# One gather semaphore, one weighing instruction and one wait per block in an edge-attention loop

### What is the reference?

```python
q = (h @ Wq + bq).reshape(n, HD, HEADS) * scaling      # n = 12500, 8 heads of 32
k = (h @ Wk + bk).reshape(n, HD, HEADS)
v = (h @ Wv + bv).reshape(n, HD, HEADS)
s = jnp.einsum('edh,edh->eh', q[rows], k[cols])        # one score per edge and head
m = jax.ops.segment_max(s, rows, num_segments=n)
e = jnp.exp(s - m[rows])
z = jax.ops.segment_sum(e, rows, num_segments=n)
attn = e / z[rows]
out = jax.ops.segment_sum(attn[:, None, :] * v[cols], rows, num_segments=n)
```

### What does the change do?

All 14 gathers of a buffer count on one semaphore, and `product(i, 0)` waits for all of them, while the wait in `product(i, 2)` goes. `weigh` is one instruction over 14 tiles in place of one over 8 and one over 6. `add_tiles` waits once, for that instruction, and then adds all 14 tiles.

```diff
-HALVES = (range(0, 8), range(8, 14))
...
-        kv_in = [[sem(f"kv_in{u}_{half}") for half in range(2)] for u in range(RING)]
+        kv_in = [sem(f"kv_in{u}") for u in range(RING)]
...
                 wait(pool, agg_done, i - 2)
                 pool.nop(nofuse=True)
-                for half in range(2):
-                    for t in HALVES[half]:
-                        pool.indirect_dma_start(
-                            out=kv[u][:, t, 0:2 * D], out_offset=None, in_=kv_rows,
-                            in_offset=bass.IndirectOffsetOnAxis(ap=src_idx[:, i, t:t + 1],
-                                                                axis=0)).then_inc(kv_in[u][half], 16)
+                for t in range(B):
+                    pool.indirect_dma_start(
+                        out=kv[u][:, t, 0:2 * D], out_offset=None, in_=kv_rows,
+                        in_offset=bass.IndirectOffsetOnAxis(ap=src_idx[:, i, t:t + 1], axis=0)).then_inc(kv_in[u], 16)
...
                 if g == 0:
-                    dve.wait_ge(kv_in[u][0], 16 * len(HALVES[0]) * (i // RING + 1))
-                if g == 2:
-                    dve.wait_ge(kv_in[u][1], 16 * len(HALVES[1]) * (i // RING + 1))
+                    dve.wait_ge(kv_in[u], 16 * B * (i // RING + 1))
...
                 dve.wait_ge(exp_got, i + 1)
-                for part in HALVES:
-                    rows = slice(part[0], part[-1] + 1)
-                    v = kv[u][:, rows, D:2 * D].rearrange("p t (d h) -> p t d h", h=H)
-                    e = e_ps[:, :, rows].rearrange("p h t -> p t h").unsqueeze(2).broadcast_to([P, len(part), HD, H])
-                    nc.vector.tensor_tensor(v, v, e, ALU.mult).then_inc(ev_got, 1)
+                v = kv[u][:, :, D:2 * D].rearrange("p t (d h) -> p t d h", h=H)
+                e = e_ps.rearrange("p h t -> p t h").unsqueeze(2).broadcast_to([P, B, HD, H])
+                nc.vector.tensor_tensor(v, v, e, ALU.mult).then_inc(ev_got, 1)
...
-            def add_tiles(i, half):
+            def add_tiles(i):
                 u = i % RING
-                if half == 0:
-                    pe.wait_ge(hot_got, i + 1)
-                pe.wait_ge(ev_got, 2 * i + half + 1)
-                for t in HALVES[half]:
+                pe.wait_ge(hot_got, i + 1)
+                pe.wait_ge(ev_got, i + 1)
+                for t in range(B):
                     last = nc.tensor.matmul(sum_ps[:, :], onehot[i % 2][:, t, :], kv[u][:, t, D:ROW], start=t == 0,
                                             stop=t == B - 1 and i == 0)
-                if half == 0:
-                    return
                 if i > 0:
...
                 if i > 0:
-                    add_tiles(i - 1, 0)
-                    add_tiles(i - 1, 1)
+                    add_tiles(i - 1)
```

### What does the profiler show before the change?

The page is one execution under the profiler, slowest core; times in us unless marked ns, Lnnn a source line. Parts: engine busy times, 40 slices in busy tenths (PEclk is TensorE's granted clock), DMA queues, the critical chain, the costliest instruction groups (busy, mean ns, idle before and its releaser), DMA issues. The chain is left out here.

```text
span 5843.7 us, 61145 instructions
## 1 busy us (share of the span) xinstructions
PE 4320.1 (74%) x18733; PEld 3404.0 (58%) x18733; DVE 3264.6 (56%) x6715; ACT 2232.1 (38%) x4597; POOL 3194.8 (55%) x3356
## 2 busy tenths in 40 slices
PE   7788888888888888799999999654554554554554
PEld 5566666666666666588888888543443443444443
DVE  7688889988998888654545454322222222222222
ACT  5565556656655555455555555200000000000000
POOL 0277777777777777200000000377777777777776
PEclk9898999999999999899999999877777777777777
DMA  7777778887787877445454544444444444444443
GB/s 229 255 241 237 244 244 246 247 245 245 245 246 241 244 241 242 159 189 197 191 196 190 197 191 193 157 120 120 119 119 121 119 119 121 119 120 121 120 119 108
DMA packets 412716, 1083.33 MB, mean 185 GB/s; under 512 B 75045, under 2 KB 192862, under 8 KB 387300
## 3 DMA queue, kind: packets, MB, share of 16 engines
q0 software_dynamic: 214352, 659.52, 38.2%
q1 hardware_dynamic: 198036, 419.88, 19.8%
HBM read 789.97 MB, written 289.13 MB: 185 GB/s over the span
## 5 line engine op out<-in xcount | busy, mean ns | idle before, releaser
L1480 POOL DMA_INDIRECT msg_in<-msg_rows,msg_idx x1666 | 1586.4, 952 | 1846.3 <-POOLq L1071 1339.2
L810 POOL DMA_INDIRECT kvg<-kv_rows,src_idx x1666 | 1598.1, 959 | 673.0 <-issue 497.3
L1542 PE MATMUL sum_ps_c<-msg_in,hot 128*128 128x256 f32 x3332 | 1012.5, 477 | 1046.5 <-DMA msg_in<-msg_rows,msg_idx 1046.5
L1542 PEld LDWEIGHTS sum_ps_c<-msg_in,hot 128*128 128x128 f32 x3332 | 811.6, 248 | 1247.4 <-issue 1090.9
L1008 PE MATMUL sum_ps<-kvg,onehot 128*128 128x264 f32 x3332 | 921.0, 442 | 193.0 <-DVE kvg L893 193.0
L1498 DVE SCALAR_TENSOR_TENSOR result<-sums_c,x_in 128x256 f32<-128x256 f32 x119 | 50.6, 425 | 1593.7 <-ACT sums_c L1530 1593.7
L1008 PEld LDWEIGHTS sum_ps<-kvg,onehot 128*128 128x128 f32 x3332 | 728.2, 222 | 361.9 <-issue 213.0
L1530 ACT COPY sums_c<-sum_ps_c 128x256 f32<-128x256 f32 x119 | 44.3, 373 | 2066.6 <-PE sum_ps_c L1548 2031.7
L998 PE MATMUL qe_ps<-q_win,onehotT 128*128 128x256 f32 x3332 | 522.8, 297 | 193.9 <-DVE kvg L833 192.9
L1376 PE MATMUL big_ps<-w_hi,h_hi 128*128 128x512 f32 x1568 | 664.7, 424 | 0.0
L1376 PE MATMUL big_ps<-w_hi,h_lo 128*128 128x512 f32 x1568 | 622.6, 397 | 0.0
(11 more groups left out here) (197 smaller groups left out, 4674.6 us busy)
## 6 DMA issues: line engine op xcount, KB each, us to landing
msg_rows<-msg SPq DMA_DIRECT2D x196, 1024.0 KB, 3.9
local_wide<-local_rows SPq DMA_DIRECT2D x119, 448.0 KB, 5.3
kvg<-kv_rows,src_idx POOLq DMA_INDIRECT x1666, 4.0
msg_in<-msg_rows,msg_idx POOLq DMA_INDIRECT x1666, 2.8
kv_rows<-kv_two SPq DMA_DIRECT2D x48, 512.0 KB, 3.0
agg_rows<-sums SPq DMA_DIRECT2D x119, 132.0 KB, 4.0
hT_win<-hT_rows SPq DMA_DIRECT2D x119, 128.0 KB, 5.0
x_in<-x_rows SPq DMA_DIRECT2D x119, 128.0 KB, 2.3
```

Of the source, the lines that this page charges most:

```text
L810: pool.indirect_dma_start(out=kv[u][:, t, 0:2 * D], out_offset=None, in_=kv_rows, in_offset=bass.IndirectOffsetOnAxis(ap=src_idx[:, i, t:t ...
L1480: pool.indirect_dma_start(out=msg[u][:, t, :], out_offset=None, in_=msg_rows, in_offset=bass.IndirectOffsetOnAxis(ap=msg_idx[:, i, t:t + 1 ...
L1542: last = nc.tensor.matmul(sum_ps[u][:, :], hot[u][:, t, :], msg[u][:, t, :], start=t == 0, stop=t == B - 1 and isinstance(i, int) and i == 0)
```

### How long did it take before?

| what | value |
|---|---|
| time, median of 3 runs (lowest, highest) | 5841.7 us (5838.51, 5845.77) |
| the profiled execution: time, span | 5845.3 us, 5843.7 us |
| busy share of the span: PE, DVE, ACT, POOL | 74%, 56%, 38%, 55% |
| 400 to 2350 us: time that GpSimd's gathers wait for the adding (PE sum_ps) | 57.8 us in 75 waits |
| 400 to 2350 us: time that DVE waits for gathered rows | 6.7 us in 5 waits |
| median time from the issue of a gather into kvg to its landing | 4.0 us |
| granted TensorE clock, 600 to 800 us | 0.91 of full speed |

### What did the forecast say?

GpSimd's gathers nearly set the old pace; the buffer ring was to set the new one. About 20.5 us a block, 2.4 us more for 119 blocks, adds 285 us: about 6,125 us, between 6,020 and 6,230.

### Faster or slower?

The edit cost 5.8% of the run time.

The kernel after takes 6181.5 us (median of 8 runs, 6180.26 to 6184.18), beside 5841.2 us for the kernel before (5836.34 to 5849.28, 8 runs). The ratio is 1.0581, with a 95% interval from 1.0569 to 1.0592: 340 us slower. The range, 6,020 to 6,230 us, holds it; the forecast of 6,125 us was 56 us short.

What follows compares the result with a forecast made beforehand.

Steps and rivals of the forecast that it cites:

- The wait for all gathers binds: Attention loop on VectorE: the first product now needs the last gather, landing at 785.5, 5.8 us later than it started.
- The sum for two iterations: Attention loop's buffer ring: 19.0 us to the freed buffer plus 20.7 us to iteration j + 2, 39.7 us together.
- How often the adding is slow: Adding on TensorE: 9.15 us at the lower clock, expected over half of the blocks, giving about 20.5 us a block.
- What the adding wait costs: Adding in the attention loop: it began 1.6 us before the weighing's end and now begins behind it, freeing the buffer later.
- What the change removes: Weighing on VectorE: one instruction for two saves perhaps 0.1 us of the 3.95 us pair, off GpSimd's path.
- The way to the other side: Attention loop: earlier landings or GpSimd further ahead hide the waits, 17.6 us a block, near 5,800 us; faster, chance 0.03.

### Why was the prediction right in direction and somewhat short in size?

**The main cause.** The kernel became 340 us slower (5.81%) because two waits came to cover a whole block where they had covered a part of it. VectorE now waits for all 14 gathers before the first product, 391.7 us in 93 blocks (400 to 2350 us), where it waited 6.7 us before; and TensorE starts the adding only behind the whole weighing. The loop from a freed buffer through 14 gathers, their landing, an iteration of VectorE and the adding back to a freed buffer then sets the pace, at 21.0 us a block in place of 18.1. Put into the kernel before by itself, the gather wait costs 4.07%, the adding wait 4.67%; they close different loops, and the two losses do not add. TensorE's clock takes part in the loss: with repeated matmuls to keep TensorE busy, the kernel after is 3.5% over before and not 5.8%.

**The wait for all gathers binds: right.** The prediction said that the first product would start 5.8 us later than it did, since only the third product had needed the last gather. With this wait alone moved, and both semaphores kept, the kernel took 6084.6 us (4.07% over before). So it is the place of the wait that costs, and not the number of semaphores. The adding was slow in 84 of 97 blocks of that run, so a part of the 4.07% may be TensorE's clock; how much is not shown. The Trainium skill's page "DMA: Bandwidth & Descriptors", section "Rules for kernel authors", advises to issue a DMA early and wait on its semaphore late; the trace agrees, with the 391.7 us in place of 6.7.

**The sum for two iterations: right in form, short in one term.** The prediction gave 19.0 us from the start of an iteration to the freed buffer and 20.7 us from there to the product on it. A turn of the trace after has 20.5 and 20.7 us. The second term was met, though its parts moved: the product starts 3.6 us after the last issue, not 4.0, and GpSimd starts later, 0.75 us and not 0.3 us behind the freed buffer. In the first term the weighing ended somewhat sooner, after 11.1 us in place of 11.7, but the adding took longer than the prediction allowed: it was taken as 6.5 us and, "over half of the blocks", as 9.15, which gave 20.5 us a block. The stretch measured 21.00, beside 18.14 before; 2.86 us more a block for 119 blocks is 340 us. The 16.9 us between two starts of VectorE's work, which the prediction took for VectorE's pace, are one turn only: over the stretch it was busy 1737.4 us of 1950, 16.2 us a block.

**How often the adding is slow: the term that was too small.** In the kernel before, the 28 adding matmuls of a block take 6.47 us where they start at a clock of 1.00 and 7.90 to 9.50 us where they start at 0.50. The prediction expected the slow adding in over half of the blocks, with no more reason than that idle TensorE makes it no rarer. Over half was what the kernel before had already: 62 of 107 blocks (400 to 2350 us), 7.71 us on average over all 107. In the kernel after, all 93 blocks are slow, 8.63 us on average; with that the prediction's own sum gives 20.9 us a block. The gap ahead of the adding grew from 1.6 to 3.2 us, and in the turn shown the clock falls from 1.00 to 0.50 in it. With the queries' matmuls repeated ahead of that gap, which is only extra work, the kernel after fell to 6053.2 us and one adding matmul from 480 to 389 ns. Keeping TensorE busy thus takes back 2.3 points of the 5.8, and 3.5 points remain. The kernel before was not run with such extra work, so the cost of the waits at an equal clock is not measured; an estimate puts it between 3.5 and 4.6%, since GpSimd's 17.6 us a block let the kernel before become at most about 60 us faster. The Trainium skill's page "TensorE: Matmul & The Clock Gate", section "What's actually happening", says that the array's clock is throttled by default and released by activity; the trace agrees, at 0.50 behind the gap and 1.00 at the end of the adding.

**What the adding wait costs: mis-told.** The prediction charged it only by the 1.6 us later release of a buffer, 0.8 us a block. Between the gather wait alone (6084.6 us) and both waits (6181.5 us) lie 97 us, which is 0.8 us a block. But put into the kernel before by itself it takes 6119.0 us, 4.67% over before, by a loop that the prediction did not name: the adding, the list transposes that stand behind it in TensorE's order, the borders that VectorE makes from them, and the next weighing, 20.48 us a turn. With the same matmuls repeated to keep TensorE busy, the kernel with that wait takes 5893.0 us, 0.63% over. So alone it costs mostly through the clock. The two losses do not add, 4.07 and 4.67% alone and 5.81% together. That fits an iteration which waits for its gathers while the transposes are done: VectorE's wait for them is 314.5 us with the adding wait alone and 23.4 us in the kernel after.

**What the change removes: right.** The prediction gave one weighing instruction in place of two some 0.1 us. One weighing instruction takes 3.88 us and the two took 3.95 us. With the adding behind one wait, the kernel takes 6120.6 us with the weighing merged and 6119.0 us with it in two: no gain that can be measured.

**The way to the other side did not come.** The prediction's way to a faster kernel was that GpSimd runs far enough ahead. It did not, and the wait was not hidden: GpSimd now stands idle for buffers for 321.9 us, where it waited 57.8.

### What carries over to other kernels?

Before merging the semaphores or the halves of a tile, find for each merged wait what its first half used to overlap with, and sum the loop through the buffer ring that closes when the wait covers all of it; here the saved instruction was worth under 0.1 us a block, and the closed loops cost 2.9 us. Remove or add one wait at a time when testing, since several loops may lie close above the old pace and their losses hide one another. Where a wait opens a gap on TensorE ahead of a critical burst, price that burst at the lower clock, and look for work that can fill the gap.

### What did the runs show of the hardware that was not expected?

The adding ran slow behind short gaps of TensorE too. In the kernel before, with a gap of at most 1.6 us just ahead of the adding, its 28 matmuls took 6.47 us in 45 of 107 blocks and 7.90 to 9.50 us in the other 62, where the clock over its first 1.5 us was 0.50. With the gather wait alone moved, behind gaps of the same length, 84 of 97 blocks were slow. In the kernel after, where the gap is 3.2 us in most blocks, all 93 were slow, and in the block shown the clock stood at 0.50 for 3.8 us of the matmuls behind it. With the repeated matmuls, which leave 1.3 us at most, none of 98 was slow.

Work done for nothing paid. Eight matmuls run three times over took 3.11 us in a block in place of 1.2 us, and the kernel with the adding wait alone went from 6119.0 us (4.67% over before) to 5893.0 us (0.63% over).
